# The second halving add of the query-pair products, on POOL instead of VectorE

## The chip, the cores and the metric

The kernel runs on one core of a Trainium2 chip. The metric is device time in microseconds (us), from one launch, of the whole program. The median over 3 runs of the kernel before is 232.97 us (231.91 to 233.64).

The engines are TensorE (PE, with its weight loads PEld), VectorE (DVE), ScalarE (ACT), GpSimd (POOL) and SyncE (SP, which only issues DMAs here). Each works through its own list of instructions in order, and a wait on a semaphore holds everything behind it on that engine.

## What is computed

Sixteen batches of 128 rows and 256 positions go through a gated long convolution with attention-like products, and then through a mixture of eight experts, two of which count for each token.

```python
kv = jnp.einsum('bhil,bhjl->bijhl', k_, v_)          # here k and v are the same tensor
y = jnp.fft.irfft(jnp.fft.rfft(kv, n=2*L) * jnp.fft.rfft(ssm_kernel, n=2*L))[..., :L]
out = y + kv * D[None, None, None, :, None]
out = jnp.einsum('bijhl,bhil->bjhl', out, q_)        # q = layernorm(x)
...
x = x + xattn(ctx, ctx, layernorm(x), ssm_kernel, D, 8)
x = x + ffn(layernorm(x), w_gate, W1, b1, W2, b2)    # 8 experts, top 2, gelu
```

There are 16 heads of 8 rows. Since k and v are equal, the pair (i, j) equals (j, i), and only 5 x 8 pairs of a head are convolved.

## The kernel before

The 16 batches are taken in four groups of four (`G = 4`, `GB = 4`). The position axis lies on the 128 partitions in two chunks (`NC = 2`), so a head of a group has 8 columns of chunk and batch (`CB = 8`). The heads are taken two at a time: a *step* is two heads (`HS = 2`), and a group has 8 steps (`STEPS`), numbered 0 to 7.

A step goes round the engines like this:

- POOL multiplies the pairs: `pairs` (L906) writes `kv`, 640 elements in each partition, into one of four places of a ring (`RING`). It waits (`y_ok`) until TensorE has read what stood there.
- TensorE convolves by a matmul with a Toeplitz matrix, for each head into one of two PSUM banks `y_ps` (L297, L298). It waits for `kv_ok`, and for `z_ok` of the head two before, whose bank it takes.
- VectorE multiplies with the queries: `times_q` (L631, L638) reads `y_ps` from PSUM and `qx` from SBUF, and writes 64 products for each output into `z`, with a ninth block of 8 columns at 64 to 72.
- The 64 products are folded. The *first add* (`fold` with k = 0, L648) adds the upper 32 columns to the lower 32, for 16 rows of head, chunk and batch: 128x512 elements. The *second add* (`fold` with k = 1, also L648) makes 16 out of 32: 128x256. Both are VectorE's. Then POOL, in `folds`, makes 8 of 16 (the *third add*, L913, 128x128) and adds the ninth block while it writes `o_sb` (the *last add*, L919, 128x128). Semaphores `fold1`, `fold2`, `fold3` and `o_ok` count these four.

`attend(g, s)` on VectorE interleaves: the products of step s, head 0, then the first add of step s - 1, the products of head 1, then the second add of step s - 1. The adds of the last step are in `attend_rest`. When all eight steps of a group have counted `o_ok`, TensorE transposes `o_sb` (`attention_T`, L364), VectorE adds that to x (`residual`, L668), the second norm follows (`norm2`, POOL's `rstd_2`, ScalarE's `normed`), and then logits, router and experts.

The groups are pipelined by hand: pass t of `iteration` on each engine holds the last steps of group t, the first steps of group t + 1 (steps 0 to 5 on VectorE), and the experts of group t - 1. A pass before the first (t = -1) does only steps of group 0; passes 1 and 2 are a loop (`Fori`) and are called the steady passes below; pass 3 has no next group. What stands where within a pass is written out by hand on each engine. On POOL a steady pass begins with the first norm's `rstd_1`, the pair products of step 0 of the next group, two *low parts* of the experts' hidden values (`low`, L924, `hl`), then `folds` of steps 5, 6 and 7, then pair products, two more low parts, pair products, `rstd_2`, and after that pair products and `folds` of the next group in turn. On VectorE the experts' products `weigh(n, e)` (L754) stand between the steps, and `weigh` of experts 4 to 7 waits for the low part of expert e - 4, whose place in `hw` it takes; four more low parts (L760) are VectorE's own. The router's short instructions (L694 to L741) end in `comb`, which TensorE's `combine_T` (L316) transposes.

Of the kernel before, what the change touches and what calls it, by code (L numbers as in the profile page):

```python
# [19 lines left out]
H, DH = 16, 8  # L20
# [10 lines left out]
HS = 2  # L31
STEPS = H // HS
# [9 lines left out]
def block_kernel(nc, x, k_src, toep_src, d_src, wgate, w1, b1t, w2, b2, out):  # L42
    F32 = mybir.dt.float32
    F32R = mybir.dt.float32r
    ALU = mybir.AluOpType
# [4 lines left out]
    with ctx:  # L50
# [6 lines left out]
        def sem(name):  # L57
            return ctx.enter_context(nc.semaphore(name))
# [110 lines left out]
        z_ok = sem("z_ok")  # L169
        fold1 = sem("fold1")  # L170
        fold2 = sem("fold2")
# [34 lines left out]
        def after(eng, s, value):  # L206

            if not isinstance(value, int) or value > 0:
                eng.wait_ge(s, value)
# [376 lines left out]
        def _(dve):  # L586
# [50 lines left out]
                    "p c (d i) -> p c d i", d=ND - 2)[:, :, :, 0:DH]  # L637
                nc.vector.tensor_tensor(mirror, yv[:, :, 1:ND - 1, :], q_near, ALU.mult).then_inc(z_ok, 1)  # L638

            def fold(g, s, k):  # L640

                if k == 0:
                    dve.wait_ge(z_ok, g * H + (s + 1) * HS)
                else:
                    dve.wait_ge(fold1, g * STEPS + s + 1)
                n = 32 >> k
                zz = z[:, s % RING].rearrange("p h c w -> p (h c) w")
                nc.vector.tensor_tensor(zz[:, :, 0:n], zz[:, :, 0:n], zz[:, :, n:2 * n],  # L648
                                        ALU.add).then_inc((fold1, fold2)[k], 1)

            def attend(g, s):

                for k in range(HS):
                    times_q(g, s * HS + k)
                    if s:
                        fold(g, s - 1, k)

            def attend_rest(g):

                for k in range(2):  # L660
                    fold(g, STEPS - 1, k)

            def residual(g):

# [123 lines left out]
            def iteration(t, prev, tail, nxt):  # L788

                n = t - 1  # L790
                if tail:
                    if prev and nxt:
                        norm1(t + 1)
                    attend(t, 6)
# [3 lines left out]
                if tail:  # L798
                    attend(t, 7)
                    attend_rest(t)  # L800
# [3 lines left out]
                if nxt:  # L804
                    attend(t + 1, 0)
                    if not tail:
                        add_diagonal(3)
# [75 lines left out]
        def _(pool):  # L883
# [24 lines left out]
            def folds(g, s):  # L908

                zz = z[:, s % RING].rearrange("p h c w -> p (h c) w")  # L910
                n = g * STEPS + s + 1
                pool.wait_ge(fold2, n)
                nc.gpsimd.tensor_tensor(zz[:, :, 0:8], zz[:, :, 0:8], zz[:, :, 8:16], ALU.add).then_inc(fold3, 1)  # L913
                pool.wait_ge(fold3, n)
                if s == 0:
                    after(pool, oT_ps, g * 2)
                dst = o_sb[:, :, s * HS * DH:(s + 1) * HS * DH].rearrange("p c (h j) -> p h c j", h=HS)
                zh = z[:, s % RING]
                nc.gpsimd.tensor_tensor(dst, zh[:, :, :, 0:8], zh[:, :, :, 64:72], ALU.add).then_inc(o_ok, 1)  # L919
# [17 lines left out]
            def iteration(t, prev, tail, nxt):  # L937
# [9 lines left out]
                if tail:  # L947
                    folds(t, 5)
                    folds(t, 6)
                    folds(t, 7)  # L950
                    if nxt:
                        pairs(t + 1, 1)
# [91 lines left out]
```

## Time and profile before

| | |
|---|---|
| median of 3 runs | 232.97 us |
| profiled execution | 232.3 us, its span 230.6 us |
| busy: PE, PEld | 193.5 us (84%), 159.4 us (69%) |
| busy: DVE | 187.9 us (81%) |
| busy: POOL | 129.2 us (56%) |
| busy: ACT | 85.0 us (37%) |
| mean granted TensorE clock | 0.948 |
| DMA | 11.84 MB, mean 51 GB/s |

Busy time is the time in which an engine has an instruction under way, waits inside an instruction included. The chain that ended last is followed back from the last instruction, at each step to what released it. In lists of instructions, "[1.71 <-POOL o_sb L919]" means that the engine had stood idle for 1.71 us and that POOL's write of `o_sb` in line 919 ended this.

### The profile page before, as it was taken

The page shows a single profiled execution, that of the slowest core. Times are in us where ns is not written, and L with a number is a line of the kernel's source. Part 1 is how long each engine was busy: PE and PEld are TensorE (multiplying, and loading weights), DVE is VectorE, ACT ScalarE, POOL GpSimd, SP SyncE. Part 2 cuts the span into 40 slices and gives each one's busy share as a digit, 9 for nine tenths or more (in the row PEclk, how much of TensorE's full clock was granted, in tenths as well). Part 3 has the DMA queues.
Part 4 walks back from the last instruction along what each step waited for, and adds up shares of the span by engine and source line. Part 5 has one row for each costly group of instructions (what it writes and reads, how often), then busy time and mean ns, then how long its engine had stood idle before and what let it go on. Part 6 is the DMA issues. An engine that isn't in the chain of part 4 may idle for free.

```text
span 230.6 us, 3525 instructions
## 1 busy us (share of the span) xinstructions
PE 193.5 (84%) x1056; PEld 159.4 (69%) x1056; DVE 187.9 (81%) x470; ACT 85.0 (37%) x156; POOL 129.2 (56%) x153
## 2 busy tenths in 40 slices
PE   0097766494979899979999899979999699999995
PEld 0074445374758578968988579969887597988885
DVE  5899999999869999995778999988879896625531
ACT  2180703040224376620244373802143617246510
POOL 6886887697564689533533888623637550306200
PEclk9999999957599999995999999998999999999999
DMA  6999020020001100000132000000100000020001
GB/s 229 396 353 325 21 68 0 3 70 0 0 0 28 42 4 0 3 0 0 47 111 71 0 0 0 0 0 23 46 23 3 0 0 4 23 68 3 0 23 68
DMA packets 9964, 11.84 MB, mean 51 GB/s; under 512 B 1120, under 2 KB 8416, under 8 KB 9952
## 3 DMA queue, kind: packets, MB, share of 16 engines
q1 hardware_dynamic: 9424, 11.16, 14.5%
q10 hardware_dynamic: 528, 0.52, 0.7%
q8 instruction: 6, 0.10, 0.2%
q14 instruction: 6, 0.05, 0.1%
HBM read 9.59 MB, written 2.10 MB: 51 GB/s over the span
## 4 chain that ended last, share of the span: by engine, by line
DVE 44%; PE 37%; issue 9%; POOL 4%; ACT 2%; DMA 2%; DVEq 1%; ACTq 0%
DVE z L648 10%; DVE z L631 6%; PE m_ps L272 5%; PE m_ps L273 5%; DVE st L601 5%; PE m_ps L274 5%; PE y_ps L297 5%; DVE z L638 5%; DVE hl L760 3%; DVE hw L754 3%; PE y_ps L298 2%; DVE xl L779 2%; DVE x_sb L668 2%; PE ob_ps L328 2%; DMA x_sb<-x 2%
## 5 line engine op out<-in xcount | busy, mean ns | idle before, releaser
L297 PE MATMUL y_ps<-kv,toep 128*128 128x320 f32 x128 | 52.8, 497 | 9.8 <-DVE z L638 8.9
L648 DVE TENSOR_TENSOR z<-z 128x512 f32<-128x512 f32 x64 | 49.8, 783 | 0.1
L906 POOL TENSOR_TENSOR kv<-kx 128x640 f32<-128x640 f32 x32 | 41.4, 1297 | 0.0
L913 POOL TENSOR_TENSOR z<-z 128x128 f32<-128x128 f32 x32 | 19.9, 620 | 38.3 <-DVE z L648 38.3
L298 PEld LDWEIGHTS y_ps<-kv,toep 128*128 128x128 f32 x128 | 27.2, 213 | 12.5 <-issue 3.9
L631 DVE TENSOR_TENSOR z<-y_ps,qx 128x320 f32<-128x320 f32 x64 | 30.8, 482 | 5.8 <-PE y_ps L298 5.7
L297 PEld LDWEIGHTS y_ps<-kv,toep 128*128 128x128 f32 x128 | 22.9, 210 | 15.8 <-DVE z L638 9.1
L754 DVE TENSOR_TENSOR hw<-hg,ob_ps 128x512 f32<-128x512 f32 x32 | 21.2, 681 | 12.4 <-PE ob_ps L328 10.5
L517 ACT ACTIVATE hg<-m_ps,b_sb 128x512 f32<-128x512 f32 x32 | 22.0, 698 | 25.2 <-PE m_ps L274 25.1
L523 ACT CAST hh<-hw 128x512 fp32r<-128x512 f32 x32 | 19.6, 628 | 30.4 <-DVE hw L754 30.4
L298 PE MATMUL y_ps<-kv,toep 128*128 128x160 f32 x128 | 30.7, 325 | 0.0
L272 PE MATMUL m_ps<-xh,w1h 128*128 128x512 f32 x64 | 26.0, 407 | 0.0
L924 POOL TENSOR_TENSOR hl<-hw,hh 128x512 fp32r<-128x512 f32 x16 | 21.1, 1339 | 7.9 <-ACT hh L523 7.9
L273 PE MATMUL m_ps<-xl,w1h 128*128 128x512 f32 x64 | 25.2, 394 | 0.0
L274 PE MATMUL m_ps<-xh,w1l 128*128 128x512 f32 x64 | 25.2, 394 | 0.0
L496 ACT ACTIVATE xn<-x_sb,sh,rs 128x256 f32<-128x256 f32 (+1 forms) x32 | 16.6, 590 | 16.4 <-POOL sh L889 16.1
L638 DVE TENSOR_TENSOR z<-y_ps,qx 128x192 f32<-128x192 f32 x64 | 22.0, 344 | 0.0
L919 POOL TENSOR_TENSOR o_sb<-z 128x128 f32<-128x128 f32 x32 | 19.0, 593 | 2.7 <-POOL z L913 0.3
L272 PE MATMUL m_ps<-w2h,hh 128*128 128x256 f32 x48 | 15.7, 327 | 2.1 <-DVE hl L760 2.1
L887 POOL TENSOR_TENSOR rs<-mo,half 128x4 f32<-128x4 f32 x8 | 8.8, 1106 | 12.0 <-DVE mo L609 12.0
L930 POOL TENSOR_TENSOR exp<-euler,second 128x4 f32<-128x4 f32 x4 | 4.1, 1019 | 19.7 <-DVE lrec L718 19.7
L282 PE MATMUL tr_ps<-ident,xn 128*128 128x128 f32 x32 | 5.2, 314 | 11.2 <-ACT xn L496 11.2
(120 smaller groups left out, 417.1 us busy)
## 6 DMA issues: line engine op xcount, KB each, us to landing
kx<-k SPq DMA_DIRECT2D x8, 384.0 KB, 3.2
toep<-ssm SPq DMA_DIRECT2D x4, 512.0 KB, 7.5
out<-x_sb SPq DMA_DIRECT2D x16, 128.0 KB, 1.7
x_sb<-x SPq DMA_DIRECT2D x1, 1024.0 KB, 11.7
hw<-w SPq DMA_DIRECT2D x2, 512.0 KB, 11.0
hg<-w SPq DMA_DIRECT2D x1, 1024.0 KB, 5.2
x_sb<-x ACTq DMA_DIRECT2D x1, 512.0 KB, 4.0
x_sb<-x SPq DMA_DIRECT2D x1, 512.0 KB, 6.4
```

Of the source, the lines that this page charges most:

```text
L272: nc.tensor.matmul(o, ah, bh, start=start, stop=False)
L273: nc.tensor.matmul(o, ah, bl, start=False, stop=False)
L274: return nc.tensor.matmul(o, al, bh, start=False, stop=stop)
L297: nc.tensor.matmul(yp[:, 0:2 * n], toep[:, h, 0:P], k, start=True, stop=False)
L298: nc.tensor.matmul(yp[:, n:2 * n], toep[:, h, P:2 * P], k[:, 0:n], start=False, stop=True).then_inc(y_ok, 1)
L517: nc.scalar.activation(hg[:, e % RING, :], m1_ps[e % 2][:], ACT.Gelu, bias=b1_sb[:, e:e + 1], scale=1.0).then_inc(gelu_ok, 1)
L631: nc.vector.tensor_tensor(rows[:, :, 0:NPAIR].rearrange("p c (d i) -> p c d i", d=ND), yv, q_far, ALU.mult)
L638: nc.vector.tensor_tensor(mirror, yv[:, :, 1:ND - 1, :], q_near, ALU.mult).then_inc(z_ok, 1)
L648: nc.vector.tensor_tensor(zz[:, :, 0:n], zz[:, :, 0:n], zz[:, :, n:2 * n], ALU.add).then_inc((fold1, fold2)[k], 1)
L754: nc.vector.tensor_tensor(hw[:, e % RING, :], hg[:, e % RING, :], ob_ps[e % 2][:], ALU.mult).then_inc(hw_ok, 1)
L906: nc.gpsimd.tensor_tensor(dst, near, far, ALU.mult).then_inc(kv_ok, 1)
L924: nc.gpsimd.tensor_tensor(hl[:, e, :], hw[:, e % RING, :], hh[:, e, :].bitcast(F32), ALU.subtract).then_inc(hl_ok, 1)
```

## The change

The second add moves from VectorE to POOL, with the same operands and the same place in `z`. VectorE's `fold` does the first add alone and `attend` calls it after the first head of a step; POOL's `folds` waits for `fold1`, does the second add, waits for it (`fold2`) and goes on with its two adds.

```diff
-            def fold(g, s, k):
-                if k == 0:
-                    dve.wait_ge(z_ok, g * H + (s + 1) * HS)
-                else:
-                    dve.wait_ge(fold1, g * STEPS + s + 1)
-                n = 32 >> k
+            def fold(g, s):
+                dve.wait_ge(z_ok, g * H + (s + 1) * HS)
                 zz = z[:, s % RING].rearrange("p h c w -> p (h c) w")
-                nc.vector.tensor_tensor(zz[:, :, 0:n], zz[:, :, 0:n], zz[:, :, n:2 * n],
-                                        ALU.add).then_inc((fold1, fold2)[k], 1)
+                nc.vector.tensor_tensor(zz[:, :, 0:32], zz[:, :, 0:32], zz[:, :, 32:64], ALU.add).then_inc(fold1, 1)
             def attend(g, s):
                 for k in range(HS):
                     times_q(g, s * HS + k)
-                    if s:
-                        fold(g, s - 1, k)
+                    if s and k == 0:
+                        fold(g, s - 1)
             def attend_rest(g):
-                for k in range(2):
-                    fold(g, STEPS - 1, k)
+                fold(g, STEPS - 1)
...
             def folds(g, s):
                 zz = z[:, s % RING].rearrange("p h c w -> p (h c) w")
                 n = g * STEPS + s + 1
+                pool.wait_ge(fold1, n)
+                nc.gpsimd.tensor_tensor(zz[:, :, 0:16], zz[:, :, 0:16], zz[:, :, 16:32], ALU.add).then_inc(fold2, 1)
                 pool.wait_ge(fold2, n)
                 nc.gpsimd.tensor_tensor(zz[:, :, 0:8], zz[:, :, 0:8], zz[:, :, 8:16], ALU.add).then_inc(fold3, 1)
```

Line numbers behind the edit shift: in the changed kernel the first add is L644, and POOL's pair products, second, third and last add are L900, L907, L909 and L915.

On POOL, in the first group of batches, the rows of one step and the start of the next were, before (the shapes are partitions, rows, columns):

```order
L913 TENSOR_TENSOR z<-z 128x16x8 [waits fold2]
L919 TENSOR_TENSOR o_sb<-z 128x2x8x8 [waits fold3]
L906 TENSOR_TENSOR kv<-kx 128x640 [waits y_ok]
L913 TENSOR_TENSOR z<-z 128x16x8 [waits fold2]
L919 TENSOR_TENSOR o_sb<-z 128x2x8x8 [waits fold3]
L906 TENSOR_TENSOR kv<-kx 128x640 [waits y_ok]
```

The same place of the changed kernel's POOL:

```order
L907 TENSOR_TENSOR z<-z 128x16x16 [waits fold1]
L909 TENSOR_TENSOR z<-z 128x16x8 [waits fold2]
L915 TENSOR_TENSOR o_sb<-z 128x2x8x8 [waits fold3]
L900 TENSOR_TENSOR kv<-kx 128x640 [waits y_ok]
L907 TENSOR_TENSOR z<-z 128x16x16 [waits fold1]
L909 TENSOR_TENSOR z<-z 128x16x8 [waits fold2]
L915 TENSOR_TENSOR o_sb<-z 128x2x8x8 [waits fold3]
L900 TENSOR_TENSOR kv<-kx 128x640 [waits y_ok]
```

Each step has one more instruction on POOL, ahead of the pair products of a later step, and the wait at the step's head is now for the first add.

On VectorE, in the first group, two steps were, before (`y_ps0` and `y_ps1` are the two PSUM banks, one for each head of a step):

```order
L631 TENSOR_TENSOR z<-y_ps0,qx 128x8x40
L638 TENSOR_TENSOR z<-y_ps0,qx 128x8x3x8
L648 TENSOR_TENSOR z<-z 128x16x32
L631 TENSOR_TENSOR z<-y_ps1,qx 128x8x40
L638 TENSOR_TENSOR z<-y_ps1,qx 128x8x3x8
L648 TENSOR_TENSOR z<-z 128x16x16
L631 TENSOR_TENSOR z<-y_ps0,qx 128x8x40
```

The same place of the changed kernel's VectorE:

```order
L631 TENSOR_TENSOR z<-y_ps0,qx 128x8x40
L638 TENSOR_TENSOR z<-y_ps0,qx 128x8x3x8
L644 TENSOR_TENSOR z<-z 128x16x32
L631 TENSOR_TENSOR z<-y_ps1,qx 128x8x40
L638 TENSOR_TENSOR z<-y_ps1,qx 128x8x3x8
L631 TENSOR_TENSOR z<-y_ps0,qx 128x8x40
```

The products of the next step's first head now stand right behind those of the second head. TensorE's and ScalarE's lists are the same as before.

## Rows read from the trace of the kernel before

**Rows 1.** The page's chain that ended last, share of the span by engine

```profile
DVE 44%; PE 37%; issue 9%; POOL 4%; ACT 2%; DMA 2%; DVEq 1%; ACTq 0%
```

**Rows 2.** Groups by line and shape: busy us, mean ns | idle before, releaser

```profile
L648 DVE TENSOR_TENSOR z<-z 128x512 f32<-128x512 f32 x32 | 29.6, 926 | 0.0
L648 DVE TENSOR_TENSOR z<-z 128x256 f32<-128x256 f32 x32 | 20.5, 640 | 0.1
```

**Rows 3.** Timeline of VectorE, first group: start us, duration us, engine, line, instruction

```profile
17.74 1.07 DVE L648 TENSOR_TENSOR z<-z 128x512 f32<-128x512 f32 x1
...
26.54 0.68 DVE L648 TENSOR_TENSOR z<-z 128x512 f32<-128x512 f32 x1
...
27.80 1.22 DVE L648 TENSOR_TENSOR z<-z 128x256 f32<-128x256 f32 x1
```

**Rows 4.** Timeline of POOL, first group, one step and the end

```profile
26.57 0.96 POOL L919 TENSOR_TENSOR o_sb<-z 128x128 f32<-128x128 f32 x1
27.49 1.25 POOL L906 TENSOR_TENSOR kv<-kx 128x640 f32<-128x640 f32 x1
29.10 0.45 POOL L913 TENSOR_TENSOR z<-z 128x128 f32<-128x128 f32 x1 [0.36 <-DVE z L648]
29.63 0.97 POOL L919 TENSOR_TENSOR o_sb<-z 128x128 f32<-128x128 f32 x1
...
39.43 0.46 POOL L919 TENSOR_TENSOR o_sb<-z 128x128 f32<-128x128 f32 x1
```

**Rows 5.** Timeline of POOL, steady pass, a step undisturbed by VectorE

```profile
104.30 0.46 POOL L913 TENSOR_TENSOR z<-z 128x128 f32<-128x128 f32 x1 [4.08 <-DVE z L648]
104.84 0.46 POOL L919 TENSOR_TENSOR o_sb<-z 128x128 f32<-128x128 f32 x1
105.25 1.25 POOL L906 TENSOR_TENSOR kv<-kx 128x640 f32<-128x640 f32 x1
```

**Rows 6.** Timeline of TensorE, transposes of `o_sb`, first group

```profile
39.94 1.09 PE L364 MATMUL tr_ps<-ident,o_sb 128*128 128x128 f32 x8 [1.71 <-POOL o_sb L919]
```

**Rows 7.** Timeline of POOL ahead of `o_sb`, steady pass, and the last pass

```profile
79.98 2.71 POOL L924 TENSOR_TENSOR hl<-hw,hh 128x512 fp32r<-128x512 f32 x2
82.65 0.91 POOL L913 TENSOR_TENSOR z<-z 128x128 f32<-128x128 f32 x1
...
86.39 0.45 POOL L919 TENSOR_TENSOR o_sb<-z 128x128 f32<-128x128 f32 x1
...
88.03 2.52 POOL L924 TENSOR_TENSOR hl<-hw,hh 128x512 fp32r<-128x512 f32 x2
...
181.53 0.84 POOL L913 TENSOR_TENSOR z<-z 128x128 f32<-128x128 f32 x1 [2.46 <-DVE z L648]
```

**Rows 8.** Timeline of TensorE, steady pass, two waits

```profile
87.20 1.09 PE L364 MATMUL tr_ps<-ident,o_sb 128*128 128x128 f32 x8 [0.24 <-ACT qx L490]
...
100.82 0.38 PE L272 MATMUL m_ps<-w2h,hh 128*128 128x256 f32 x1 [1.04 <-DVE hl L760]
```

**Rows 9.** Timeline of VectorE, steady passes: second add, low parts, a product

```profile
96.37 0.41 DVE L648 TENSOR_TENSOR z<-z 128x256 f32<-128x256 f32 x1
96.70 4.07 DVE L760 TENSOR_TENSOR hl<-hw,hh 128x512 fp32r<-128x512 f32 x4
...
140.06 0.69 DVE L754 TENSOR_TENSOR hw<-hg,ob_ps 128x512 f32<-128x512 f32 x1 [0.31 <-POOL hl L924]
```

**Rows 10.** Timeline of VectorE, POOL and TensorE, end of the first router

```profile
66.41 1.13 DVE L736 TENSOR_TENSOR oh2w<-oh,tw 128x32 f32<-128x32 f32 x1
...
66.22 1.28 POOL L906 TENSOR_TENSOR kv<-kx 128x640 f32<-128x640 f32 x1
...
68.40 0.66 PE L316 MATMUL tr_ps<-ident,comb 128*128 128x128 f32 x4 [1.64 <-DVE comb L741]
```

**Rows 11.** Stretches of 4 us: length, busy us by engine, granted clock, DMA share, GB/s

```profile
104.00:108.00 4.00, 4.00 (x13) 3.21 (x13) 1.65 (x5) 0.00 (x0) 2.12 (x3) 0.50 0.00 0
108.00:112.00 4.00, 4.00 (x28) 4.00 (x28) 3.43 (x17) 1.51 (x2) 0.55 (x1) 0.74 0.10 34
180.00:184.00 4.00, 2.19 (x11) 1.45 (x9) 3.81 (x8) 2.10 (x4) 2.32 (x5) 1.00 0.00 0
```

## The prediction

> **What bounds the kernel now.** I read the chain that ended last first. No engine owns it: VectorE (DVE) has 44% of it, TensorE (PE) 37%, GpSimd (POOL) 4% [rows 1]. Read alone, this favours the change: VectorE is the scarcest engine and POOL hardly counts. The groups of instructions show what is moved: 32 second adds at a mean of 640 ns on VectorE, beside 926 ns for a first add of twice the size [rows 2]. Both means hide something, so I went on to the instructions in order of time.
>
> In the first group of batches, with nothing else running, VectorE's second add lasts 1.22 us while its first add lasts 0.68 [rows 3], although it has half the elements. POOL's pair products (L906) run from 27.49 to 28.74, and the second add that began at 27.80 ends at 29.02, 0.28 behind them [rows 3, 4]. In the other direction, POOL's last add lasts 0.97 when VectorE's first add lies across it [rows 3, 4] and 0.46 where VectorE reads PSUM [rows 5]. So an add of VectorE with both inputs in SBUF and an instruction of POOL exclude each other, and the late one waits. VectorE's products with the queries (L631, L638) have one input in PSUM and are not held.
>
> The Trainium skill, "SBUF — State Buffer", section "SBUF: two separate sides", says the same of the shared port pair: the first of VectorE and GpSimd holds it for a whole instruction. By that rule an interposed first add would cost POOL its whole length of about 0.60, where the rows give 0.45 (below); ten such places would make the sum 1.5 us longer.
>
> Hence a step of that stretch takes POOL 3.07 us: last add to pair products 0.92, pair products 1.25, wait for VectorE's second add 0.36, third add to last add 0.54 [rows 4, 5]. POOL is all but full there. Its end at 39.89 [rows 4] releases TensorE, which had waited 1.71 us for `o_sb` [rows 6]. In the steady passes the same queue ends at 86.84 [rows 7], and TensorE goes on at 87.20, last held by ScalarE for 0.24 [rows 8]: slack of 0.3 us. So POOL's 44% of idle time lies elsewhere; in front of each `o_ok` it has next to none.
>
> **What the change removes.** 32 second adds on VectorE. Undisturbed, one takes 0.41, of which 0.33 shows, since the next instruction starts under its tail (96.37 to 96.70) [rows 9]: 10.6 us of VectorE, and the waits for POOL in front of them. On the path this counts only where VectorE is late for TensorE and POOL isn't.
>
> **What it adds.** 32 adds of 128x256 on POOL, which no row shows there. POOL's 128x128 add takes 0.46 [rows 5]; its 128x512 subtraction 1.26 (a pair 2.52) [rows 7]. A line through the two gives 0.46 + 128 x 0.80/384 = 0.72. Not below 0.46, the half-size add, and not above 0.92, two of them; the pair products, 640 elements in 1.25 [rows 4], lie below the line, so I take 0.72 rather than more. POOL waits for its own add before the next: 0.08 as between third and last add (0.54 - 0.46) [rows 5], so 0.80 each. A step's three adds take 0.80 + 0.54 + 0.41 = 1.75 (104.30, 104.84, 105.25 in [rows 5]), where two took 0.95.
>
> The Trainium skill, "GPSIMD Engine Reference", section "Engine selection", speaks against the change: elementwise work belongs on VectorE, as two-input operations are about twice as slow on GpSimd. Twice the 0.33 would be 0.66, and the sum would be some 1.0 us shorter; no row so far shows this add on POOL.
>
> **The handover.** POOL's third add lasted 0.91 instead of 0.46 where a waiting VectorE add came between [rows 7]: 0.45 for each first add that falls into a busy POOL (0.51 in [rows 4]). Lower bound nothing, if it falls into a gap.
>
> **First group, +2.0.** VectorE's first add of step 0 ends at 18.81 [rows 3]. POOL starts at 18.89; with one interposed first add its pair products of step 4 start at 18.89 + 0.80 + 0.54 + 0.41 + 0.45 = 21.09. From there a step is 1.25 + 1.75 + 0.45 = 3.45 (it was 3.07; the wait of 0.36 goes, 0.80 comes). Four steps reach the pair products of the next group at 34.89, which end at 36.14. Then steps 5, 6 and 7 with one more interposed add: 3 x 1.75 + 0.05 + 0.45 = 5.75, so 41.89 against 39.89. What VectorE saves there waits at TensorE for POOL's pair products.
>
> **First router, +0.8.** TensorE waited 1.64 us for `comb`, and VectorE's L736 was held until POOL's pair products ended (66.22 + 1.28 = 67.50, L736 until 67.54) [rows 10]. These follow a step's adds, now 0.80 more. In later passes TensorE is busy ahead of `combine_T`, which covers it. Between 45 and 60 us the long subtractions hold the other engine as before; I count nothing.
>
> **Steady passes t = 1 and 2, +1.3 each.** POOL's two subtractions from 79.98 end at 82.50 without an interposed second add [rows 7]. Then 3 x 1.75 + 0.05 and two interposed first adds: 88.70 instead of 86.84. VectorE, and with it POOL's start, is 0.33 earlier by the second add of step 4: 88.37, late by 1.53. TensorE's transposes slip 1.2 (0.3 slack), but behind them in POOL's queue stand pair products and two low parts, and VectorE's `weigh(6)` waits for the first of these with no slack (0.31 idle, released by `hl`) [rows 9]: it and the second norm slip the full 1.5. VectorE's four low parts, 4.07 us in alternation with POOL [rows 9], start 0.2 earlier: a second add of 0.33 is gone, and the new POOL add lies mostly under products from PSUM. Net 1.3.
>
> **Last pass, +0.1.** There are no pair products; POOL waits 2.46 us for VectorE ahead of step 6 [rows 7]. What VectorE gains, POOL's two longer steps use.
>
> SP's reloads of `kx` wait for pair products, and stores for `out_ok`: both move along, and the stretches read show a DMA share of at most 0.10 [rows 11].
>
> **Sum.** 2.0 + 0.8 + 2 x 1.3 + 0.1 = 5.5. The profiled execution took 232.3 us (its span 230.6), 0.7 below the median of 232.97. 232.3 + 5.5 = 237.8 us.
>
> **Bounds.** With 0.46 instead of 0.72, eight steps in the first group save 2.1, the router 0.26, each steady pass 0.8, the last pass 0.4: 237.8 - 4.4 = 233.4. With 0.92, the first group takes 1.6 more, the router 0.2, each steady pass 0.6, the last 0.5: 241.3.
>
> **Rivals.**
> 1. The handover is free: VectorE, with less to do, puts its first adds where POOL holds nothing. The first group's six cost 2.7 less, each steady pass's two 0.9 less: 237.8 - 4.5 = 233.3, no change that can be told. For it: VectorE becomes movable in time. Against: in a queue that is never idle no gap is long enough, and rows 4 and 7 show stalls even now.
> 2. Faster: VectorE's lead reaches TensorE. In each steady pass TensorE waits 1.04 us at 100.82 for VectorE's low part [rows 8], and after it the granted clock is 0.50 and 0.74 in two stretches of 4 us (the lower of the two levels, 1.2 instead of 2.4 GHz, for part of them) [rows 11]: 2.0 + 1.04 us of lost work. If VectorE were 1.04 us earlier against TensorE, wait and low clock could both go: 4.1 per pass, 237.8 - 8.2 = 229.6. Against: the lead computed there is 0.2, and POOL's lateness eats it.
> 3. The longer waits bring the low clock. If TensorE's wait for `o_sb`, 1.2 longer, also lets the clock fall, each steady pass loses another 3.0: 243.9. Against: between 180 and 184 us TensorE was busy for only 2.19 of 4 us, with the clock at 1.00 [rows 11].
>
> **How the numbers follow.** Forecast, with its spread in the new add's length: 0.66. Rival 1, and mixtures with a short add: 0.17. Rival 2: 0.08. Rival 3: 0.09. A change of about 1%, 2.3 us, is what a measurement of this kernel can tell from none: faster means below 230.6, slower above 235.3. Slower holds nearly all of the forecast and rival 3: 0.74. Same holds rival 1 and the forecast's low end: 0.18. Faster: 0.08. The range runs from 233.0, just below the short add and rival 1, to 241.3, the long add.
>
> **What would show it.** Right: POOL's new add near 0.72 and above 0.46; pair products of the first group about 3.45 us apart; `o_sb` complete near 41.9, and TensorE waiting for it longer in three places; VectorE's busy time down by 10 us or more, and its idle time up by more. Wrong: a POOL step still near 3.07 us; TensorE's transposes of `o_sb` at 39.9 or earlier; a granted clock of 1.00 in the stretch behind the low parts.

## The result, and the profile after

The changed kernel takes 239.31 us (median of 4 runs, 237.99 to 240.28) against 233.01 (231.91 to 233.64) before: a ratio of 1.0289, 95% interval 1.0247 to 1.0331. It is slower by 6.3 us. Here and below a ratio compares the undisturbed executions of a kernel with those of the kernel before that ran beside it, so it need not be the quotient of the two medians. The profiled execution took 238.0 us, its span 235.9.

| | before | after |
|---|---|---|
| span of the profiled execution | 230.6 us | 235.9 us |
| busy: PE | 193.5 us | 198.1 us |
| busy: DVE | 187.9 us | 175.4 us |
| busy: POOL | 129.2 us | 151.6 us |
| mean granted TensorE clock | 0.948 | 0.927 |

The page's chain that ended last, by engine, after (for [rows 1]):

```profile
PE 42%; POOL 24%; DVE 22%; issue 6%; ACT 2%; DMA 2%; DVEq 1%; POOLq 0%; ACTq 0%
```

VectorE's share fell from 44% to 22%, and POOL's rose from 4% to 24%. The engine that hardly counted is now on a quarter of the path.

The page's groups after, busy time, mean ns and idle time in front (for [rows 2]; L644 is the first add, L907 the second):

```profile
L644 DVE TENSOR_TENSOR z<-z 128x512 f32<-128x512 f32 x32 | 30.8, 962 | 0.1
L907 POOL TENSOR_TENSOR z<-z 128x256 f32<-128x256 f32 x32 | 28.3, 884 | 20.1 <-DVE z L644 20.1
```

VectorE's 20.5 us of second adds became 28.3 us on POOL.

POOL's timeline in the first group, after (start us, duration us; for [rows 4]):

```profile
25.11 1.70 POOL L900 TENSOR_TENSOR kv<-kx 128x640 f32<-128x640 f32 x1
26.78 0.73 POOL L907 TENSOR_TENSOR z<-z 128x256 f32<-128x256 f32 x1
27.58 0.46 POOL L909 TENSOR_TENSOR z<-z 128x128 f32<-128x128 f32 x1
28.12 0.46 POOL L915 TENSOR_TENSOR o_sb<-z 128x128 f32<-128x128 f32 x1
28.53 1.25 POOL L900 TENSOR_TENSOR kv<-kx 128x640 f32<-128x640 f32 x1
...
33.03 1.18 POOL L907 TENSOR_TENSOR z<-z 128x256 f32<-128x256 f32 x1
...
35.23 1.70 POOL L900 TENSOR_TENSOR kv<-kx 128x640 f32<-128x640 f32 x1
...
42.20 0.45 POOL L915 TENSOR_TENSOR o_sb<-z 128x128 f32<-128x128 f32 x1
```

No line has a wait in brackets: POOL is never idle here. The new add takes 0.73 us alone and 1.18 with a first add of VectorE in between. From 25.11 to 35.23 three steps pass, 3.37 us each, and `o_sb` is complete at 42.65, where it was 39.89.

VectorE's timeline in that stretch, after (for [rows 3]):

```profile
18.76 0.68 DVE L644 TENSOR_TENSOR z<-z 128x512 f32<-128x512 f32 x1
...
29.11 0.49 DVE L631 TENSOR_TENSOR z<-y_ps,qx 128x320 f32<-128x320 f32 x1 [2.74 <-POOL o_sb L915]
```

VectorE runs ahead, and then stands for 2.74 us until POOL comes round.

TensorE's timeline, after: the transposes of `o_sb` of the four groups and those of the first `comb` (for [rows 6, 8, 10]):

```profile
42.70 1.09 PE L364 MATMUL tr_ps<-ident,o_sb 128*128 128x128 f32 x8 [3.83 <-POOL o_sb L915]
...
70.26 0.66 PE L316 MATMUL tr_ps<-ident,comb 128*128 128x128 f32 x4 [2.18 <-DVE comb L735]
...
91.78 1.77 PE L364 MATMUL tr_ps<-ident,o_sb 128*128 128x128 f32 x8 [2.62 <-POOL o_sb L915]
...
142.27 1.09 PE L364 MATMUL tr_ps<-ident,o_sb 128*128 128x128 f32 x8 [2.59 <-POOL o_sb L915]
...
187.18 1.61 PE L364 MATMUL tr_ps<-ident,o_sb 128*128 128x128 f32 x8 [2.30 <-POOL o_sb L915]
```

In all four groups TensorE now waits for POOL, 11.3 us in all. Before, it waited 1.71 us for POOL in the first group and 1.81 in the last; in the two steady passes ScalarE had ended that wait, after 0.24 us [rows 8].

POOL's timeline ahead of `o_sb` in the steady pass, after (for [rows 7]):

```profile
81.65 1.25 POOL L900 TENSOR_TENSOR kv<-kx 128x640 f32<-128x640 f32 x1
82.86 3.06 POOL L920 TENSOR_TENSOR hl<-hw,hh 128x512 fp32r<-128x512 f32 x2
85.88 1.18 POOL L907 TENSOR_TENSOR z<-z 128x256 f32<-128x256 f32 x1
...
91.19 0.46 POOL L915 TENSOR_TENSOR o_sb<-z 128x128 f32<-128x128 f32 x1
```

The queue takes 10.0 us from its pair products to `o_sb` (81.65 to 91.65). The first add that lies across the low parts stretches them to 3.06, and another stretches the new add to 1.18.

Stretches of 4 us after (length, busy us of PE, PEld, DVE, ACT and POOL, granted clock, DMA share, GB/s; for [rows 11]):

```profile
44.00:48.00 4.00, 3.20 (x8) 2.10 (x8) 3.83 (x16) 0.00 (x0) 1.85 (x2) 0.57 0.00 0
...
72.00:76.00 4.00, 4.00 (x13) 3.08 (x13) 1.51 (x5) 1.33 (x3) 2.42 (x4) 0.63 0.11 12
...
92.00:96.00 4.00, 4.00 (x16) 3.33 (x15) 2.66 (x6) 0.57 (x1) 4.00 (x4) 0.57 0.00 0
...
104.00:108.00 4.00, 3.53 (x28) 3.18 (x27) 4.00 (x6) 1.52 (x2) 1.08 (x1) 1.00 0.00 0
108.00:112.00 4.00, 4.00 (x18) 3.32 (x18) 2.30 (x7) 0.00 (x0) 2.85 (x4) 0.64 0.00 0
...
156.00:160.00 4.00, 3.81 (x29) 3.37 (x29) 2.97 (x8) 0.00 (x0) 1.54 (x3) 1.00 0.00 0
...
188.00:192.00 4.00, 4.00 (x22) 3.81 (x21) 3.73 (x11) 0.62 (x1) 1.59 (x2) 0.62 0.00 0
...
200.00:204.00 4.00, 4.00 (x25) 4.00 (x26) 2.42 (x14) 1.51 (x2) 1.01 (x1) 0.66 0.09 32
```

Behind the longer waits for `o_sb` the clock falls: to 0.57, 0.57 and 0.62 here, and to 0.67 from 144 to 148 us. In the second steady pass it stays at 1.00 behind the low parts, where it had been 0.76.

Stretch by stretch, in the spans of the two profiled executions:

| from, to | before | after | change |
|---|---|---|---|
| start, first transposes of `o_sb` | 39.94 | 42.70 | +2.76 |
| to the first transposes of `comb` | 28.46 | 27.56 | -0.90 |
| to `o_sb` of pass 1 | 18.80 | 21.52 | +2.72 |
| to `o_sb` of pass 2 | 50.42 | 50.49 | +0.07 |
| to `o_sb` of pass 3 | 46.35 | 44.91 | -1.44 |
| to the end | 46.6 | 48.7 | +2.1 |

These add up to the 5.3 us between the two spans. Each column is one execution. Single stretches differ by up to 1.7 us between executions of the same instructions, as two runs below show.

### The profile page after: what moved, and what is told of

Same layout as the page of the kernel before. It is cut to its first block, busy times and chain, and to the rows that moved or that the text cites. A ratio compares the mean times of both kernels' runs of the same rounds, so it can differ in the third digit from the quotient of the medians.

```text
span 235.9 us, 3511 instructions
## 1 busy us (share of the span) xinstructions
PE 198.1 (84%) x1056; PEld 164.4 (70%) x1056; DVE 175.4 (74%) x438; ACT 84.6 (36%) x156; POOL 151.6 (64%) x185
## 4 chain that ended last, share of the span: by engine, by line
PE 42%; POOL 24%; DVE 22%; issue 6%; ACT 2%; DMA 2%; DVEq 1%; POOLq 0%; ACTq 0%
POOL z L907 6%; PE y_ps L297 5%; PE m_ps L272 5%; PE m_ps L273 5%; PE m_ps L274 5%; POOL hl L920 4%; POOL z L909 4%; POOL o_sb L915 4%; DVE st L601 4%; DVE z L644 3%; POOL kv L900 3%; DVE hl L754 3%; PE y_ps L298 3%; PE tr_ps L364 2%; PE ob_ps L328 2%
## 5 line engine op out<-in xcount | busy, mean ns | idle before, releaser
L297 PE MATMUL y_ps<-kv,toep 128*128 128x320 f32 x128 | 55.2, 518 | 7.4 <-DVE z L638 4.1
L900 POOL TENSOR_TENSOR kv<-kx 128x640 f32<-128x640 f32 x32 | 42.0, 1316 | 0.0
L907 POOL TENSOR_TENSOR z<-z 128x256 f32<-128x256 f32 x32 | 28.3, 884 | 20.1 <-DVE z L644 20.1
L298 PEld LDWEIGHTS y_ps<-kv,toep 128*128 128x128 f32 x128 | 28.6, 223 | 13.6 <-issue 5.7
L297 PEld LDWEIGHTS y_ps<-kv,toep 128*128 128x128 f32 x128 | 24.0, 218 | 12.9 <-DVE z L638 6.5
L298 PE MATMUL y_ps<-kv,toep 128*128 128x160 f32 x128 | 31.8, 334 | 0.0
L644 DVE TENSOR_TENSOR z<-z 128x512 f32<-128x512 f32 x32 | 30.8, 962 | 0.1
L272 PE MATMUL m_ps<-xh,w1h 128*128 128x512 f32 x64 | 26.7, 418 | 0.0
L915 POOL TENSOR_TENSOR o_sb<-z 128x128 f32<-128x128 f32 x32 | 16.1, 502 | 2.7 <-POOL z L909 0.3
L909 POOL TENSOR_TENSOR z<-z 128x128 f32<-128x128 f32 x32 | 16.0, 499 | 2.5
L881 POOL TENSOR_TENSOR rs<-mo,half 128x4 f32<-128x4 f32 x8 | 8.8, 1105 | 12.4 <-DVE mo L609 12.4
L364 PE MATMUL tr_ps<-ident,o_sb 128*128 128x128 f32 x32 | 5.6, 330 | 11.3 <-POOL o_sb L915 11.3
```

The lines of the kernel that those rows point to most:

```text
L272: nc.tensor.matmul(o, ah, bh, start=start, stop=False)
L297: nc.tensor.matmul(yp[:, 0:2 * n], toep[:, h, 0:P], k, start=True, stop=False)
L298: nc.tensor.matmul(yp[:, n:2 * n], toep[:, h, P:2 * P], k[:, 0:n], start=False, stop=True).then_inc(y_ok, 1)
L644: nc.vector.tensor_tensor(zz[:, :, 0:32], zz[:, :, 0:32], zz[:, :, 32:64], ALU.add).then_inc(fold1, 1)
L900: nc.gpsimd.tensor_tensor(dst, near, far, ALU.mult).then_inc(kv_ok, 1)
L907: nc.gpsimd.tensor_tensor(zz[:, :, 0:16], zz[:, :, 0:16], zz[:, :, 16:32], ALU.add).then_inc(fold2, 1)
```

## The experiments

Three theories stand in the expectations. **P**: POOL's queue ahead of `o_sb` has become longer, so the move costs in the first group and in steps 5 to 7, and nowhere else. **X**: adds of VectorE and instructions of POOL exclude each other, so each moved add costs much the same wherever it stands. **C**: the longer waits bring the low clock, and that is where the time goes.

**The second add left out on both engines.**

```diff
-                nc.gpsimd.tensor_tensor(zz[:, :, 0:16], zz[:, :, 0:16], zz[:, :, 16:32], ALU.add).then_inc(fold2, 1)
-                pool.wait_ge(fold2, n)
```

> Theory P (POOL's time): the loss is the time that POOL's added add takes ahead of each complete o_sb. Theory X (exclusion): it is the time for which the new POOL adds hold VectorE. Theory C (clock): it is TensorE's lower clock behind longer waits. This kernel leaves the second add out on both engines, so that its output lacks those 16 columns of every sum. Against the changed kernel it takes 32 x 0.80 us from POOL and nothing from VectorE; against the kernel before it takes only VectorE's adds away. P: a first-group step falls to 1.25 + 0.95 + 0.45 = 2.65 us on POOL, o_sb of the first group is complete near 37, and the kernel takes 228 to 230 us: POOL's adds cost 9 to 11, VectorE's own cost 3 to 5. X: VectorE's first adds, 962 ns in the mean, fall below 800. C: the mean granted clock rises above that of the kernel before (0.948).

Measured: 223.21 us beside 232.93 before, ratio 0.9591 (0.9546 to 0.9636). P's 228 to 230 was too high, though the first `o_sb` was complete at 37.37, near the 37 that P said: VectorE's second adds are worth 9.7 us of the kernel before, POOL's 16.1 of the changed one (239.31 - 223.21). C's sign came too, a mean clock of 0.961. X's sign did not: the first adds became longer, not shorter, as the kernel's groups on the page show.

```profile
L644 DVE TENSOR_TENSOR z<-z 128x512 f32<-128x512 f32 x32 | 35.1, 1097 | 0.1
```

1097 ns against 926 before [rows 2]. In the first group five of them last 1.57 or 1.58 us, begun while POOL's pair products run: the stall that the second adds had there falls on the first adds.

**Half of POOL's second add**, 8 of its 16 rows.

```diff
-nc.gpsimd.tensor_tensor(zz[:, :, 0:16], zz[:, :, 0:16], zz[:, :, 16:32], ALU.add).then_inc(fold2, 1)
+nc.gpsimd.tensor_tensor(zz[:, 0:8, 0:16], zz[:, 0:8, 0:16], zz[:, 0:8, 16:32], ALU.add).then_inc(fold2, 1)
```

> POOL's second add is done for 8 of the 16 rows only (128x128 instead of 128x256), so half of the sums lack columns. P: the add takes 0.46 instead of 0.73; eight of them in the first group give 2.1 us back, three in each steady pass 0.8 each, the last pass up to 0.8: 4 us less than the changed kernel, 235.3. X: the same direction, but the gain follows VectorE's first adds, which would shorten by 0.1 us in the mean. C: no proportion; the time follows the granted clock. If the count of POOL instructions mattered and not their length, it would stay at 239.

Measured: median 232.96 beside 232.93, but its ten runs lie between 227.93 and 237.83; the ratio is 0.9858 (0.9798 to 0.9919), which is 229.6 us (228.2 to 231.0). It lies between the run without the add and the changed kernel, as a cost that grows with POOL's time would have it. P's 235.3 missed, since half of the add gave back more than forecast; how much more, the spread leaves open.

**TensorE kept busy ahead of `o_sb`**, to keep the clock up: 14 transposes of a constant whose result nobody reads.

```diff
+                pe.wait_ge(z_ok, (g + 1) * H + (1 if nxt else 0))
+                for _ in range(FILL):
+                    nc.tensor.matmul(y_ps[0][:, 384:512], ident[:], ident[:], start=True, stop=True)
                 pe.wait_ge(o_ok, (g + 1) * STEPS)
```

> The changed kernel, with 14 extra matmuls of 128 columns (about 1.9 us) on TensorE ahead of each wait for o_sb, into PSUM columns that nothing reads, once VectorE has read the bank. They take away TensorE's idleness there and leave POOL and VectorE as they are. C: the granted clock behind the transposes of o_sb (0.57 in 92 to 96 us, 0.67 in 144 to 148, 0.62 in 188 to 192) goes to 1.00, and the time falls by up to 4.5 us, to 235. P: the waits' ends do not move, since POOL sets them; o_sb of the first group is complete at the same distance behind the first add (23.2 us), and the time falls by at most what the low clock costs on the path, 1 to 2 us: 237.5 to 239.

Measured: 240.43 us beside 232.93, ratio 1.0334 (1.029 to 1.0379). Its stretches, in the columns of before, show that the filler did what it was for:

```profile
44.00:48.00 4.00, 1.92 (x9) 1.33 (x8) 3.83 (x16) 0.00 (x0) 1.85 (x3) 1.00 0.00 0
...
92.00:96.00 4.00, 4.00 (x29) 3.59 (x27) 3.47 (x10) 0.62 (x1) 3.25 (x3) 1.00 0.02 4
...
188.00:192.00 4.00, 4.00 (x35) 3.91 (x35) 2.27 (x5) 0.27 (x1) 2.39 (x2) 1.00 0.00 0
```

The clock is 1.00 in all three, and the time is no better. In the first of them VectorE is busy for 3.83 us in both kernels, and TensorE with the full clock is busy for less, 1.92 instead of 3.20: what the clock gave became idle time behind VectorE. From the transposes of `o_sb` to those of `comb` it took 27.50 us (43.00 to 70.50), against 27.56. So C finds nothing in the first group, though the filler's clock was the lower one from 60 to 68 us (0.59 and 0.56, against 0.66 and 0.91). In the last group it holds a part: from these transposes to the end it took 46.5 us (189.06 to 235.6) with the clock up, against 48.7 after and 46.6 before. The filler has a cost of its own: in the three later groups it overran its wait (in the last, `o_sb` was complete at 187.92 and the transposes began at 189.06), by 3.3 us in all. So the whole time, which neither C's 235 nor P's 237.5 to 239 met, does not tell what the clock is worth in those groups.

**Part of the steps back.** The kernels that follow choose by a table which engine does the second add of a step, for the first group and for the other three. `SECOND_V` names VectorE's steps, of the first group and of the others. Each engine's adds count a semaphore of their own, and POOL waits for the one that the table names.

```diff
+        SECOND_V = ((5, 6, 7), (5, 6, 7))
...
+                if k and not on_v(SECOND_V, g, s):
+                    return
...
+                dve.wait_ge(fold1, g * STEPS + s + 1)
+                nc.vector.tensor_tensor(zz[:, :, 0:16], zz[:, :, 0:16], zz[:, :, 16:32],
+                                        ALU.add).then_inc(fold2v, 1)
...
+                    if on_v(SECOND_V, g, s):
+                        pool.wait_ge(fold2v, nth(SECOND_V, g, s))
+                    else:
+                        pool.wait_ge(fold1, g * STEPS + s + 1)
+                        nc.gpsimd.tensor_tensor(zz[:, :, 0:16], zz[:, :, 0:16], zz[:, :, 16:32],
+                                                ALU.add).then_inc(fold2, 1)
+                        pool.wait_ge(fold2, nth(SECOND_P, g, s))
```

First, steps 5 to 7 back on VectorE in all groups. In the first of two kernels the last add, by a slip of mine, wrote head and column of `o_sb` in another order, the same number of elements; the second has the order of before.

```diff
-                dst = o_sb[:, :, s * HS * DH:(s + 1) * HS * DH].rearrange("p c (h j) -> p c h j", h=HS)
+                dst = o_sb[:, :, s * HS * DH:(s + 1) * HS * DH].rearrange("p c (h j) -> p h c j", h=HS)
```

> Second adds of steps 5, 6 and 7 are back on VectorE in all groups; those of steps 0 to 4 stay on POOL. P: in the steady and last passes POOL's queue ahead of o_sb is that of the kernel before, so their losses (1.3 each, forecast) go; the first group keeps its five longer steps but not the three at the end, about half of its 2.0; the router keeps 0.8: near 235. X: each second add on POOL costs alike, five of eight stay: 233.0 + 6.3 x 5/8 = 236.9.

> The kernel of the run before it, with the last add's output put in its right place (head before column); durations of instructions should not change. Second adds of steps 5, 6 and 7 on VectorE, of steps 0 to 4 on POOL. P, after the run without any second add (223.2): the same time as before the mend, 229 to 231, so three eighths of the move carry more than all of its loss. X: 236.9, as if each of POOL's adds cost alike.

Measured: 229.86 us beside 232.93, ratio 0.9894 (0.9834 to 0.9954), and mended 230.86 beside 232.29, ratio 0.9896 (0.9827 to 0.9965). The two agree. With 20 of the 32 adds still on POOL, the kernel is faster than before by 1%; by X it would keep five eighths of the loss, some 4 us. P's first forecast, near 235, missed as well, since it kept half of the first group's loss. From the end of the first add of step 0 to the complete `o_sb` of the first group it took 21.43 us in both kernels, 21.08 in the kernel before and 23.21 in the changed one: the five adds of steps 0 to 4 cost 0.35 there.

The two kernels have the same instructions, and yet from the transposes of `o_sb` of pass 1 to those of the next `comb` one took 30.10 us and the other 31.80.

**The first group back on VectorE** (the first line with a +), then **the first group and steps 5 to 7 of the others** (the second).

```diff
-        SECOND_V = ((5, 6, 7), (5, 6, 7))
+        SECOND_V = ((0, 1, 2, 3, 4, 5, 6, 7), ())
+        SECOND_V = ((0, 1, 2, 3, 4, 5, 6, 7), (5, 6, 7))
```

> Second adds of the first group are back on VectorE, those of groups 1 to 3 stay on POOL. P: the first group's term goes (2.0 us forecast, 2.1 in the trace from the first add to the complete o_sb); the rest stays: 237. X: a quarter of the loss goes, 6.4/4 = 1.6: 237.7. C: if the longest wait of TensorE (3.83 us ahead of the first o_sb) starts the low clock of 44 to 56 us, 3 us more goes: 234.

> All second adds of the first group and those of steps 5, 6 and 7 of the others on VectorE; steps 0 to 4 of groups 1 to 3 on POOL, where POOL stood idle for 1.6 to 4.1 us ahead of its third add. P: no o_sb is later than in the kernel before, and VectorE has 15 adds less: it beats both kernels, 227 to 230. X: 15 of 32 adds' loss stays: 236.

Measured beside 232.29 us: the first 235.89, ratio 1.0157 (1.0097 to 1.0218); the second 229.27, ratio 0.9845 (0.9794 to 0.9895). Of the forecasts for the first, P's 237 lies in the interval (234.5 to 237.4), X's 237.7 and C's 234 just outside; the second is where P had it, and X's 236 is out. The two differ in nine adds, steps 5 to 7 of three groups, and by 6.6 us. POOL's timeline of the first kernel, steady pass (L943 and L946 are its second and third add):

```profile
78.21 1.25 POOL L931 TENSOR_TENSOR kv<-kx 128x640 f32<-128x640 f32 x1
79.42 3.06 POOL L957 TENSOR_TENSOR hl<-hw,hh 128x512 fp32r<-128x512 f32 x2
82.44 1.18 POOL L943 TENSOR_TENSOR z<-z 128x256 f32<-128x256 f32 x1
...
88.17 1.25 POOL L931 TENSOR_TENSOR kv<-kx 128x640 f32<-128x640 f32 x1
```

The same queue of the second:

```profile
78.67 1.25 POOL L931 TENSOR_TENSOR kv<-kx 128x640 f32<-128x640 f32 x1
79.88 2.71 POOL L957 TENSOR_TENSOR hl<-hw,hh 128x512 fp32r<-128x512 f32 x2
82.56 0.91 POOL L946 TENSOR_TENSOR z<-z 128x128 f32<-128x128 f32 x1
...
86.72 1.25 POOL L931 TENSOR_TENSOR kv<-kx 128x640 f32<-128x640 f32 x1
```

9.96 us from pair products to pair products against 8.05. TensorE's timeline shows what that decides; the transposes of `o_sb` in the first kernel, pass 1, and in the second:

```profile
88.35 1.09 PE L382 MATMUL tr_ps<-ident,o_sb 128*128 128x128 f32 x8 [2.59 <-POOL o_sb L952]
```

```profile
87.10 1.09 PE L382 MATMUL tr_ps<-ident,o_sb 128*128 128x128 f32 x8 [0.24 <-ACT qx L508]
```

With the three steps back TensorE waits for ScalarE again, as before [rows 8]. P holds, and the other 15 adds on POOL, in places where it idles, are worth 3.0 us to the good (229.27 against 232.29).

The two profiled executions show where the 6.6 us are. From the transposes of `comb` to those of `o_sb` the first kernel took 20.11 and 19.80 us in passes 1 and 2, the second 18.41 and 18.13: 3.4 in front of `o_sb`. In pass 3 it was 15.68 against 15.73, so there the three adds cost nothing. The rest, 1.8 in each pass, lies behind the transposes, up to the next `comb`, where the first kernel's clock is the lower (0.52 and 0.63 from 104 to 112 us, against 0.57 and 1.00). That part varies from one execution to the next, but the mean clock of all four executions of the first kernel is lower, 0.934 to 0.948 against 0.954 to 0.962.

The first kernel has the changed kernel's instructions in groups 1 to 3, and settles what the filler left open. Behind its last transposes the clock stayed up, as in its stretch:

```profile
188.00:192.00 4.00, 4.00 (x34) 3.85 (x33) 3.52 (x10) 0.62 (x1) 2.15 (x2) 1.00 0.00 0
```

From there to the end it took 46.6 us (187.72 to 234.3), as the kernel before did, against 48.7 in the changed kernel, whose clock fell twice, to 0.62 and 0.66. TensorE's longest wait there is 0.4 us in either, so the 2.1 us go with the clock.

**Third adds of steps 5 to 7 taken from POOL as well**, on the kernel before: if only POOL's queue counted, this would gain (L673 is VectorE's third add).

```diff
+                if on_v(THIRD_V, g, s):
+                    dve.wait_ge(fold2v, nth(SECOND_V, g, s))
+                    nc.vector.tensor_tensor(zz[:, :, 0:8], zz[:, :, 0:8], zz[:, :, 8:16],
+                                            ALU.add).then_inc(fold3v, 1)
```

> The kernel before, with the third adds of steps 5, 6 and 7 moved from POOL to VectorE: the opposite move at the place where POOL is late. It takes 0.54 from POOL per step and adds about 0.3 to VectorE. P: o_sb is complete 0.9 earlier in the first and the last group, and by 1.6 in the steady passes, of which TensorE can use the 0.3 to 0.5 up to ScalarE's copies: 230.5 to 232. X or a bound VectorE: 12 adds of 0.3 more on VectorE, 236.

Measured: 237.67 us beside 232.29, ratio 1.024 (1.0173 to 1.0306). P missed, by its sign. POOL's timeline of this kernel, steady pass:

```profile
86.35 0.84 POOL L952 TENSOR_TENSOR o_sb<-z 128x128 f32<-128x128 f32 x1 [2.31 <-DVE z L673]
87.87 0.46 POOL L952 TENSOR_TENSOR o_sb<-z 128x128 f32<-128x128 f32 x1 [0.69 <-DVE z L673]
```

And VectorE's:

```profile
80.25 0.96 DVE L669 TENSOR_TENSOR z<-z 128x256 f32<-128x256 f32 x1
81.24 1.24 DVE L673 TENSOR_TENSOR z<-z 128x128 f32<-128x128 f32 x1
82.41 1.27 DVE L779 TENSOR_TENSOR hw<-hg,ob_ps 128x512 f32<-128x512 f32 x2
```

POOL's queue is shorter, but now it waits for VectorE, and `o_sb` of the first group is complete 21.34 us behind the end of the first add, 21.08 before. Most of the loss comes by another way. The third add, 0.29 alone, lasts 1.24 under POOL's low part, and two `weigh` products stand behind it, for which TensorE waits. TensorE's timeline before, and in this kernel:

```profile
80.95 0.50 PE L328 MATMUL ob_ps<-cT,pickr 128*128 128x512 f32 x1 [0.40 <-DVE hw L754]
```

```profile
83.14 0.50 PE L346 MATMUL ob_ps<-cT,pickr 128*128 128x512 f32 x1 [1.67 <-DVE hw L779]
...
90.94 1.09 PE L382 MATMUL tr_ps<-ident,o_sb 128*128 128x128 f32 x8 [0.24 <-ACT qx L508]
```

The wait is 1.27 us longer, in pass 2 as well. In pass 1 the clock falls behind it (0.63 from 84 to 88 us, 1.00 before), and from the transposes of `comb` to those of `o_sb` it took 21.62 us instead of 18.80; in pass 2 the clock stays at 1.00, and it took 19.72 instead of 18.42. `o_sb` was not what TensorE waited for: in pass 1 it was complete at 88.33, 2.6 us ahead of the transposes. So P had left VectorE out: at steps 5 to 7 it has no more room than POOL.

**Only steps 5 to 7 on POOL, in all groups** (first line with a +)**, and only the first group on POOL** (second).

```diff
-        SECOND_V = ((5, 6, 7), (5, 6, 7))
+        SECOND_V = ((0, 1, 2, 3, 4), (0, 1, 2, 3, 4))
+        SECOND_V = ((), (0, 1, 2, 3, 4, 5, 6, 7))
```

> The complement of the run with steps 5 to 7 back: second adds of steps 5, 6 and 7 on POOL in all groups, of steps 0 to 4 on VectorE. P: these three steps alone stand in POOL's queue ahead of o_sb with no room. The whole move costs 6.3 us and the five other steps gain 1 to 3, so this costs 7 to 9: 240 to 242. X: three eighths of 6.3: 235.3.

> All eight second adds of the first group on POOL, the other groups on VectorE: the first group's term by itself. P: the forecast 2.0 us, 235; the run with the first group back was 3.4 below the whole move, which allows up to 3.5: 235 to 236.5. If groups did not add up (clock, or what the wait moves later), it would be away from both.

Measured beside 232.96 us: the first 239.33, ratio 1.0202 (1.0109 to 1.0294); the second 235.87, ratio 1.0126 (1.0059 to 1.0192). Three eighths of the adds cost 2.0%, most of the whole 2.9%. By the ratio the first takes 237.7 us (235.5 to 239.8): P's 240 to 242 is too high, and X's 235.3 just too low. The first group alone costs 2.9 us, the other groups alone had cost 3.6, and together that is 6.5, beside 6.3 for the whole change.

**Two versions to beat both**: of groups 1 to 3, steps 0, 1, 3 and 4 on POOL (first line with a +), and steps 1, 3 and 4 (second).

```diff
-        SECOND_V = ((0, 1, 2, 3, 4, 5, 6, 7), (5, 6, 7))
+        SECOND_V = ((0, 1, 2, 3, 4, 5, 6, 7), (2, 5, 6, 7))
+        SECOND_V = ((0, 1, 2, 3, 4, 5, 6, 7), (0, 2, 5, 6, 7))
```

> The faster hybrid, with step 2 of groups 1 to 3 also back on VectorE: POOL does second adds of steps 0, 1, 3 and 4 of groups 1 to 3. Step 2 stands ahead of the pair products that held the first router (comb waited for 3.19 us by TensorE, 1.64 in the kernel before). P: the router's term of 0.8 goes in the first pass: 228.3 to 229. If the router does not matter: 229.3 or a little more, for three more adds on VectorE.

> As the run before it, with step 0 back on VectorE too: POOL does steps 1, 3 and 4 of groups 1 to 3. Step 0 stands among VectorE's four low parts, where the two engines alternate. Forecast of the prediction: POOL's add gains 0.2 there in each steady pass against VectorE's, so this is 0.4 to 0.6 slower than the run before it. If VectorE's add is the cheaper there, it is faster.

Measured beside 232.96 us: the first 228.71, ratio 0.9834 (0.9777 to 0.9891); the second 230.05, ratio 0.9875 (0.9824 to 0.9927). With step 2 back on VectorE TensorE's wait for the first `comb` fell from the 3.19 us of the kernel with steps 0 to 4 on POOL to 1.88, here in the first kernel's timeline of TensorE.

```profile
67.83 0.66 PE L334 MATMUL tr_ps<-ident,comb 128*128 128x128 f32 x4 [1.88 <-DVE comb L766]
```

Against its own before that kernel gained 3.0 us and this one 4.25, with intervals that overlap, so that step 2 counts is likely and not shown. Step 0 on POOL seems worth 1.3 us (230.05 - 228.71), where 0.4 to 0.6 was forecast, but these intervals overlap too. The first is the fastest version tried that forms the whole sum, 1.7% faster than before and 4.4% faster than the changed kernel (228.71 against 239.31).

## Why the prediction was right, and where it was not

The forecast was 237.8 us, slower; 239.31 lies inside the range. The sum, 5.5 us on the profiled execution, stands beside 5.7 there. But the sum holds better than its terms.

- **The new add**: 0.72 forecast, 0.73 measured. The Trainium skill, "GPSIMD Engine Reference", section "Engine selection", puts two-input work at about twice VectorE's time; the trace agrees, with 0.73 against 0.41 [rows 9]. The two adds that stay cost POOL what they did, 0.46 each.
- **The handover**: 0.45 forecast, 1.18 - 0.73 = 0.45 measured. The Trainium skill, "SBUF — State Buffer", section "SBUF: two separate sides", has the late engine wait for a whole instruction; the trace agrees in kind, but 0.45 is less than the first add's 0.60. Rival 1, no handover at all, is out.
- **First group, +2.0**: POOL's step came to 3.37, forecast 3.45. The transposes slipped by 2.76, but VectorE's first add of step 0 already ended at 19.44 instead of 18.81, ahead of any changed instruction. From there to the complete `o_sb` it took 23.21 us, 21.08 before: +2.13. The four kernels that leave this group as it was have 21.09 or 21.10, the one with this group alone on POOL 23.19. The size was right, and the +2.9 us (1.4 to 4.5) of that run agree. The parts do not add up: with steps 0 to 4 alone on POOL it is +0.35, with steps 5 to 7 alone +1.06.
- **First router, +0.8**: wrong in the net. The router from its first instruction to `comb` grew from 7.58 to 9.14 us, +1.56, since more than one of its short instructions is held by POOL's adds and pair products: L699 lasted 0.95 instead of 0.19, L731 1.18 instead of 0.19. But the router began 2.47 us earlier against `o_sb`, and the stretch came out at -0.90. The step that failed is "Between 45 and 60 us the long subtractions hold the other engine as before; I count nothing." VectorE is busy there for 3.5 to 4.0 of every 4 us, three second adds are gone from it, which had held up the next instruction by 1.85 us in all, and its first adds meet POOL otherwise. VectorE's timeline before, and after:

```profile
52.56 4.22 DVE L648 TENSOR_TENSOR z<-z 128x512 f32<-128x512 f32 x1
```

```profile
54.59 0.96 DVE L644 TENSOR_TENSOR z<-z 128x512 f32<-128x512 f32 x1
...
57.80 2.68 DVE L644 TENSOR_TENSOR z<-z 128x512 f32<-128x512 f32 x1
```

  Before, the first add of step 1 lasted 4.22 us, caught behind a subtraction of POOL, and that of step 2 0.68. After, that of step 1 comes ahead of the subtraction and lasts 0.96, and that of step 2 is caught and lasts 2.68: 1.26 us less for the two. Some 0.6 went the other way, in waits and short instructions. I had priced all of this at nothing.
- **Steady passes, +1.3 each**: the queue was right. It takes 10.0 us, forecast 9.93 (88.70 less the 78.77 at which its pair products began before). POOL's timeline before:

```profile
78.77 1.25 POOL L906 TENSOR_TENSOR kv<-kx 128x640 f32<-128x640 f32 x1
```

  From the transposes of `comb` to those of `o_sb` pass 2 came to +1.39 (19.81 from 18.42), forecast 1.2; the kernel with the first group back, whose queue is the same, has +1.31 and +1.38. Pass 1 came to +2.72. There the queue was to start 0.33 us earlier and started 1.0 later (11.39 us behind the transposes of `comb`, 10.37 before; 9.97 with the first group back). Ahead of it VectorE stood idle for 1.24 and 1.25 us, the second time for TensorE, where it had stood for 0.18 and 0.37, and the clock was 0.63 from 72 to 76 us, behind the wait for `comb`; it had been 1.00.

  What the sum had wrong is what follows the transposes of `o_sb`. I let POOL's lateness go on, but the next `comb` came 30.68 and 28.71 us behind them, 32.00 and 30.43 before: 1.32 and 1.72 less. TensorE's wait of 1.04 us for VectorE's low part is gone in both passes, and yet not as rival 2 had it. VectorE's low parts end 13.84 and 13.49 us behind the transposes, 13.57 before in both passes, so VectorE has no lead of 1.04. It is TensorE that comes later: the matmul that had waited begins 13.98 and 13.92 us behind the transposes, 13.6 before, as the clock fell behind the wait for `o_sb` (0.57 and 0.67). The new wait and its low clock take the place of ones that stood there before. In the second pass no further drop of the clock follows (1.00 from 156 to 160 us); in the first one does (0.64 from 108 to 112). From the first `comb` to `o_sb` of pass 3, where I forecast 2.7, it is 2.72 + 0.07 - 1.44 = +1.35.
- **Last pass**: +0.1 forecast up to `o_sb`, measured +0.28 (16.20 us from the transposes of `comb`, 15.92 before), and nothing forecast behind it, where there are 2.1 us. Rival 3, rejected with the clock of [rows 11], does its work here, in the group for which it was not put: the wait is 2.30 us, the clock 0.62 behind it and 0.66 from 200 to 204 us. With the clock kept up the same stretch took 46.5 us behind the filler, and 46.6 in the kernel with the first group back. In the first group the same fall costs nothing, as the filler showed. Why the clock fell behind the last wait in one kernel and not in the other stays open.
- **The sum**: its 5.5 beside 5.7 is in part luck. The router (+0.8 forecast, -0.90) and the passes up to `o_sb` of pass 3 (+2.7 forecast, +1.35) came out lower, and the first group's stretch (+2.0 forecast, +2.76 with the later first add in it) and the 2.1 us at the end, which no term had, made up for it.
- **The signs named ahead**: the new add, the pair products 3.4 us apart, longer waits for `o_sb` (in four places, not three) and VectorE's busy time, down by 12.5 us, came as said; `o_sb` was complete at 42.65, 0.8 later than the 41.9, of which 0.63 is the later first add. Of the signs against, a clock of 1.00 behind the low parts was seen in one steady pass of two.

The cause that the runs show is POOL's time in front of `o_ok`, in the first group and in the steady passes: the same add costs 2.9 us in the first group and 6.6 in steps 5 to 7 of the others, and gains 3.0 where POOL idles, 6.5 together beside the 6.3 of the whole change. The clock has a share behind those waits, 2.1 us in the last stretch of the profiled execution; what it has in the passes before, from one execution to the next, stays open, and so does why the half add spreads so widely.

## What to carry to other kernels

Before moving work to an idle engine, ask where in its queue the idle time lies: POOL idled for 44% of the time, and in the first group and the steady passes it had next to none in front of the one semaphore that released TensorE. Split such a move by place: the same instruction cost 6.6 us in nine places (in three of them, by the traces, nothing) and gained 3.0 in fifteen others. Where two engines hold each other off, look at the long instructions of either: a small shift against POOL's subtraction was worth 1.26 us, and the add that was moved takes 0.73.

## What was not expected of the hardware

VectorE's second adds were worth 9.7 us of the time, though nearly nothing waited in front of them and VectorE's busy time fell by just 12.4 when they were left out (187.9 to 175.5). On POOL they take 0.73 us, and with handover 0.88 in the mean. Short instructions suffer most: a 128x32 add of VectorE, 0.19 us alone, lasted up to 1.18 beside POOL's pair products, and a 128x128 add 1.24 instead of 0.29 beside its low parts. And a low clock on TensorE behind a wait cost nothing where VectorE set the pace: 0.57 and 1.00 gave 27.56 and 27.50 us. It cost 2.1 us in the last stretch, where TensorE hardly waited.
